# Reordered stores, refills, adds and final pass in an eight-core attention and expert kernel

## What was changed

Four things change. SyncE stores the last group's bf16 copy before its f32 copy. GpSimd refills slots 8 to 13 in pairs as the f32 store of the group held in each pair lands, instead of after all of them. The seventh expert's scatter-adds are issued ahead of pieces 121 to 125, which come behind them. The wait for `xsel` ahead of the `x2` loads is gone, and VectorE takes statistics of twelve `x2` chunks before the first halves of the last expert's output and of four after them, with the second halves between.

```diff
-            for g in range(NG):
+            def store_x1(g):
                 sync.wait_ge(s_norm, 4 * (g + 1))
                 sync.dma_start(out=x1acc[...], in_=xn[g]).then_inc(s_x1st[g], 16)
+
+            def store_x1b(g):
                 sync.wait_ge(s_nb, 4 * (g + 1))
                 sync.dma_start(out=x1bf[...], in_=x1b[g]).then_inc(s_x1b, 16)
 
+            for g in range(NG - 1):
+                store_x1(g)
+                store_x1b(g)
+            store_x1b(NG - 1)
+            store_x1(NG - 1)
+
             sync.wait_ge(s_gsc, 16 * NS * (E - 1))
-            sync.wait_ge(s_xsel, 16 * NS)
             for c in range(NCH):
...
             wload(6)
             wload(7)
-            for g in range(NG):
+            for g in range(1, NG):
                 gpsimd.wait_ge(s_x1st[g], 16)
-            for gi in range(8, RING):
-                wload(gi)
+                wload(6 + 2 * g)
+                wload(7 + 2 * g)
             for gi in range(RING, E * NPC):
                 e, k = divmod(gi - RING, NPC)
-                if k == 0 and e > 0:
+                if k == 0 and 0 < e < E - 1:
                     scatter_adds(e - 1)
+                if k == 11 and e == E - 2:
+                    scatter_adds(e)
                 wload(gi)
...
-            for i in range(NS):
-                last_half(0, i)
+
             def fin_var(i):
                 sN = S_ORDER[1][i]
                 last_half(1, i)
                 vector.bn_aggr(fin_mv[:, sN, :], fin_st[:, sN, :]).then_inc(s_fvar, 1)
 
-            stats2(0)
-            for c in range(NCH):
-                if c + 1 < NCH:
-                    stats2(c + 1)
+            for c in range(8):
+                stats2(c)
+            for c in range(12):
+                if c + 8 < 12:
+                    stats2(c + 8)
                 shift_of(c)
-                if c in (10, 13):
-                    fin_var((c - 10) // 3)
+            for i in range(NS):
+                last_half(0, i)
+            for c in range(12, NCH):
+                stats2(c)
+                shift_of(c)
+                if c % 2 == 1:
+                    fin_var((c - 13) // 2)
```

## The program it belongs to

```python
# x: (S, D)
Q, Kf, V = elu(x @ Wq.T) + 1, elu(x @ Wk.T) + 1, x @ Wv.T
num = einsum(Q, cumsum(Kf[:, :, None] * V[:, None, :]))
den = einsum(Q, cumsum(Kf))
x1 = layernorm(x + (num / (den + 1e-6)) @ Wo.T)

G, I = top_k(softmax(x1 @ Wg.T).T, K)          # each expert picks 512 tokens
h1 = gelu(x1[I] @ W1 + b1)                     # per expert: 512 x 4096
out = G[..., None] * (h1 @ W2 + b2)
new_x = zeros_like(x1).at[I].add(out)
result = layernorm(x1 + new_x)
```

## The kernel as it stood

| what | value |
|---|---|
| median of 3 runs | 1117.56 us (1114.46 to 1177.98) |
| the profiled execution's own time | 1111.8 us |
| span of its slowest core | 1109.9 us |
| spans of the 8 cores | 1090.7 to 1109.9 us |
| TensorE busy | 981.3 us, 88% of the span |
| VectorE busy | 252.0 us, 23% |
| ScalarE busy | 278.1 us, 25% |
| chain that ended last: TensorE / DMA / VectorE | 66% / 12% / 6% |

### Profiler output for the unedited kernel

One profiled execution on the slowest core, in us unless ns is written; L12 is line 12 of the kernel. 1 busy time (PEld: TensorE's weight loads), 2 busy tenths in 40 slices (PEclk: granted clock), 3 DMA queues, 4 the chain that ended last, 5 costly groups with the idle time before them and its releaser, 6 DMA issues.

```text
span 1109.9 us, 13134 instructions; the slowest of 8 cores (1090.7 to 1109.9 us)
## 1 busy us (share of the span) xinstructions
PE 981.3 (88%) x4908; PEld 452.9 (41%) x4999; DVE 252.0 (23%) x679; ACT 278.1 (25%) x419; POOL 210.0 (19%) x244
## 2 busy tenths in 40 slices
PE   4873149999999999999999999999979999999991
PEld 2431024444444444444444444444434444444440
DVE  3677735211110021002011201120112001100283
ACT  1343023301330133012311231123101330133074
POOL 0266020200320031103020302030202203020101
PEclk9775559999999999999999999999989999999996
DMA  9989979999999999999999999999999999998595
GB/s 270 330 186 225 290 175 174 172 185 178 170 169 188 174 172 165 184 173 174 164 184 174 171 163 181 177 173 163 178 180 169 161 168 177 172 163 152 178 364 224
DMA packets 39390, 210.55 MB, mean 190 GB/s; under 512 B 4448, under 2 KB 4960, under 8 KB 22304
## 3 DMA queue, kind: packets, MB, share of 16 engines
q0 software_dynamic: 26432, 161.51, 84.7%
q1 hardware_dynamic: 12464, 47.92, 12.8%
q10 hardware_dynamic: 432, 0.27, 0.1%
HBM read 306.17 MB, written 37.75 MB: 310 GB/s over the span
## 4 chain that ended last, share of the span: by engine, by line
PE 66%; DMA 12%; another core or an unknown queue 6%; DVE 6%; issue 4%; SPq 2%; POOL 1%; ACT 1%; DVEq 0%; ACTq 0%; POOLq 0%
PE bank L759 34%; PE bank L782 28%; DMA exg<-x1bf,idx 8%; DMA x1bf<-exT 2%; DMA cf_s<-cf 2%; SPq L376 1%; PE bank L698 1%; DMA exT<-x1acc,idx 1%; DVE half_st L1129 1%; PE bank L510 1%; DVE half_st L1130 1%; POOL exg L412 1%; DVE ring L882 1%; DVE outsb L1144 1%
## 5 line engine op out<-in xcount | busy, mean ns | idle before, releaser
L759 PE MATMUL bank<-exT,ring 128*128 128x512 bf16 x2006 | 445.7, 380 | 4.5 <-ACT exT L1282 1.8
L782 PE MATMUL bank<-ring,big 128*128 128x512 bf16 x1876 | 420.3, 381 | 2.3
L759 PEld LDWEIGHTS bank<-exT,ring 128*128 128x128 bf16 x2048 | 198.4, 98 | 241.8 <-issue 8.0
L782 PEld LDWEIGHTS bank<-ring,big 128*128 128x128 bf16 x1920 | 187.7, 98 | 222.8 <-issue 4.6
L1293 ACT ACTIVATE big<-bank,b1f 128x512 bf16<-128x512 f32 x256 | 175.9, 687 | 314.6 <-PE bank L759 313.5
L404 POOL DMA_DIRECT2D ring<-w x128 | 73.9, 592 | 529.3 <-PE bank L782 347.4
L1282 ACT ACTIVATE exT<-bank 128x1024 bf16<-128x1024 bf16 x32 | 32.6, 1023 | 392.9 <-PE bank L698 392.9
L1123 DVE SCALAR_TENSOR_TENSOR outsb<-bank,G,outsb 128x512 f32<-128x512 f32 x56 | 42.1, 751 | 386.8 <-PE bank L782 386.8
L412 POOL DMA_INDIRECT exg<-x1bf,idx x32 | 34.1, 1066 | 186.2 <-DVE idx L978 144.9
L994 DVE CAST b2bc<-bank 128x512 bf16<-128x512 f32 x16 | 11.1, 692 | 224.4 <-PE bank L706 224.2
L427 POOL DMA_INDIRECT x1acc<-outsb,idx x28 | 52.0, 1857 | 10.5 <-issue 9.6
(11 more groups left out here) (201 smaller groups left out, 382.7 us busy)
## 6 DMA issues: line engine op xcount, KB each, us to landing
ring<-w POOLq DMA_DIRECT2D x128, 1024.0 KB, 42.2
ring<-x1acc SPq DMA_DIRECT2D x16, 512.0 KB, 11.5
out<-ring SPq DMA_DIRECT2D x16, 512.0 KB, 8.1
big<-xT SPq DMA_DIRECT2D x3, 2048.0 KB, 16.2
ring<-x SPq DMA_DIRECT2D x3, 2048.0 KB, 22.6
x1acc<-ring SPq DMA_DIRECT2D x3, 2048.0 KB, 37.9
big<-xT SPq DMA_DIRECT2D x2, 1024.0 KB, 12.6
outsb<-x SPq DMA_DIRECT2D x1, 2048.0 KB, 25.4
```

The costliest lines, as they stand in the source:

```text
L759: mm = tensor.matmul(bank[kk % 2][:], slot[gi % RING][:, kt, 128 * jj:128 * (jj + 1)], exT2[e % 2][:, kt * KSEL:(kt + 1) * KSEL], start=(k ...
L782: mm = tensor.matmul(PS4[sN][:], h1T(8 * q + f)[:, 128 * sN:128 * (sN + 1)], slot[gi % RING][:, f, :], start=(q == 0 and f == 0), stop=(q ...
```

## On the chip

The edit cost 2.4% of the run time.

The changed kernel takes 1136.99 us (median of 4 runs, 1133.85 to 1140.29) where the kernel before takes 1116.01 us in the same comparison. The ratio is 1.0236, 95% interval 1.0206 to 1.0267: slower, where 1097 us was forecast. The ratio compares fast executions alone, while the median of the kernel before also counts one slow execution of 1177.98 us, so it is not the quotient of the two medians. The profiled execution took 1135.24 us, its slowest core 1133.5 us (1115.9 to 1133.5 us over the cores).

A forecast was written before the change was run, and what follows sets the result against it. TensorE was taken to set the time from the first expert's start to its last matmul, leaving gains only ahead and behind. 5 + 15 = 20 us off 1117.56 gave 1097 us, range 1086 to 1110 us.

The forecast's parts named there:

- 5 us ahead of the first expert: Front of the kernel: storing bf16 before f32 starts the first expert sooner; up to 10 us possible, 5 taken.
- 15 us behind the last: Final pass: earlier adds, overlapped x2 work, no TensorE stall and no VectorE lag together save 14 to 17 us.
- TensorE's short stall: At the last expert: TensorE's wait of 3.00 us was to go.
- VectorE's lag behind TensorE: Last output half: VectorE's finish from 1096.16 us, after TensorE's end at 1085.1 us, was to lose its 11.1 us lag.
- the overlap: Final pass: with the adds landed early, x2 loads and statistics run beside the last expert's matmuls; no separate size given.
- early adds: Before the final pass: without weight pieces ahead, the seventh expert's adds land near 1000 us instead of 1029.6 us.
- The slower way that was named: Pieces 121 to 127 land late, stalling TensorE 30 us or so, clock dropping: about 1128 us; slower by over 2%: 0.07.
- 13.7 were forecast: Kernel end: the 13.7 us after the last output half starts stay, perhaps a little less.
- The store order: Front: bf16 stored first, without 2 MB ahead, lands earlier than 144.86 us; 5 us taken for the first expert.
- 135 was forecast: Front: the last bf16 store, issued first, should land near 135 us instead of 144.86 us.

## Looking back

### Why the prediction was wrong

The forecast took 20 us off: 5 us ahead of the first expert, by the order of the last two stores, and 15 us behind the last, where TensorE's short stall and VectorE's lag behind TensorE were to go. The kernel took 1136.99 us instead, outside the stated 1086 to 1110 us and the other way.

**The main cause.** VectorE's new order puts the statistics and shifts of twelve x2 chunks (rows of `x1acc`, loaded for the final pass) ahead of the four operations that empty the PSUM banks which the last expert's second half needs. Applied by itself on top of the reordered stores, it makes TensorE wait 25 to 33 us and moves the ratio to the kernel before from 0.9939 to 1.0138; taken out of the full change, it moves it from 1.0236 to 1.0063. In the full change the wait of the slowest core was 39.28 us, against 3.00 us before.

**What made it worse.** The gather of the last expert's rows was issued after seven weight pieces and reached VectorE 63 to 69 us after its issue, against 14 to 20 us in the kernel before, where five of those pieces stood ahead of the adds and had landed by the time the adds had. With the old order put back and the gather left late, TensorE waited 10 to 16 us (ratio 1.0063); with the gather also moved ahead of five of the pieces, it waited for VectorE not at all (0.9948). Behind two pieces and not seven the gather took 27 to 32 us. On the slowest core of the changed kernel its four parts, issued by GpSimd at 987.2 to 991.0 us, took 54.5 to 59.4 us to land; the x2 loads, issued by SyncE from 988.0 us on, took 13.0 to 36.3 us. The Trainium skill (DMA: Bandwidth & Descriptors, Queues, rings and completion order) says that a DMA engine takes turns, packet by packet, between the queues it has work for. The trace agrees: what SyncE issued later did not stand behind GpSimd's pieces and landed first.

**The step that failed** was the overlap: "the loads and statistics of x2 then run beside the last expert's matmuls", so that TensorE's stall of 3.00 us goes. The prediction gave VectorE's new order no cost. Of the 15 us that were to go behind the last expert, the 11.1 us of lag went, but the stall grew by 36 us. Three of its assumptions were wrong.

1. That early adds mean early rows. The adds did land early (by 968 to 987 us over the cores; the forecast said near 1000). But pieces held back for the adds were then issued between the adds and the gather, and the prediction did not price the gather's place. Its rows arrived 3.1 us after TensorE's first half ended, in the mean of the cores, where they had come 10.7 us before it.
2. That statistics on an idle engine are free. They take some 30 us here, and they begin only when their inputs are there. With the rows made to land 36 us ahead of need, TensorE still waited 21.5 us: the tenth x2 chunk landed at 1049.5 us, in a stretch in which the DMA engines were busy throughout (a share of 1.00 to 1.03 from 1000 to 1060 us), and the shifts then followed ScalarE at 1.61 us each. No run has all inputs early enough, so that the order would then be free is not shown. VectorE does its work in program order, so every missing input ahead of the four freeing operations holds them up: in that run ScalarE idled 20.61 us for a shift that stood behind the ninth chunk's statistics. The Trainium skill (PSUM — Partial Sum Buffer, Engine vs sequencer instructions) calls this queue strict FIFO, and these 20.61 us agree.
3. That TensorE's 3.00 us wait would go. It grew to 39.28 us; the 35.2 us from the arrival of the rows to the first freeing operation are 5 us of bias and 30.1 us of statistics and shifts.

**The slower way that was named** was another one: weight pieces arriving late, for a time of 1128 us. In the changed kernel TensorE's long wait was ended by VectorE; in the kernel where the gather went first and the old order was kept, three cores did wait for a piece, but 3.4 us at most.

**What was right.** The lag behind TensorE's last matmul did go: the last output half started 0.1 us after it, not 11.1 us, and 13.8 us remained from there to the end where 13.7 were forecast. This gives back about 12 us (the lag was 11.1 to 12.8 us over the cores), so the order's net cost on top of the reordered stores, some 22 us (2.0%), is less than the wait. The store order was right in mechanism, and its 5 us were right within the noise: run alone, with the refills, it gave a ratio of 0.9939 (0.9921 to 0.9958), that is 4.7 to 8.8 us of 1109.36. Of these, 4.0 us are seen at the first expert's start. The bf16 store landed at 140.0 us, where 135 was forecast.

**The sum, by the measured ratios.** Stores and refills -0.6%; the new order +2.0% on top of them; the early adds, with the missing wait for the gathered rows, another +1.0% (1.0138 to 1.0236). The kernel with the adds put back and the wait still missing divides the 1.0%: it stood at 1.0180, so the missing wait cost 0.4% and the early adds 0.6%, neither clear of the noise by itself (the intervals overlap). TensorE's wait goes the same way, from 29.8 us in the mean of the cores to 37.3 without the wait for the rows and 42.7 with the early adds as well. Without that wait the gather took 24.9 us to reach VectorE, with it 16.4 us.

With the old order and the early gather, the early adds and loads brought nothing beyond the stores' gain (0.9948 against 0.9939): VectorE then takes all statistics after the first halves again, and its lag behind TensorE stays at 12.3 us on the slowest core.

### What to carry to other kernels

Before work is moved ahead of an operation that frees another engine's buffers, check when each input of that work lands; on an engine that works in program order, the freeing operation inherits the latest of those arrivals. Moving a transfer earlier in a queue also decides what will stand in front of the next transfer there, so follow the queue up to the transfer that someone waits for. Of a change with many parts each is worth measuring alone: here one part won 0.6%, and the whole lost 2.4%.

### What was not expected of the hardware

A gather of 2 MB of rows took from 14 to 69 us to reach its user with the same bytes, depending on what stood in its queue and beside it. A long wait slowed the matmuls behind it little more than a short one: after 38 to 48 us of waiting (granted clock 0.50, that is 1.2 GHz, the lower of its two levels) the matmuls of the last output half took 29.3 to 30.4 us over the cores of the changed kernel; after 3.00 us, on the slowest core of the kernel before, they took 29.47 us; with no wait they took 27.79 us.
